# Short VectorE instructions with one operand in PSUM, in a kernel of two mixture layers

## The chip, the cores and the metric

The kernel runs on one core of a Trainium2 chip. The metric is the device time of one execution in microseconds (us); three executions of the kernel before are given.

## The reference

64 sequences of 64 rows of 256 numbers go through two layers in float32. In each, a sequence picks its own expert.

```
# layer 0: adapter of 64, 16 domains
hidden = gelu(x @ down_W.T + down_b)
hidden = hidden @ expert_W[domain].T + expert_b[domain] + domain_emb[domain]
x = layernorm(hidden @ up_W.T + up_b + x, eps=1e-5) * ln_gamma + ln_beta
# layer 1: 256 -> 1024 -> 256, 8 experts
h = gelu(x @ Wi[e] + bi[e])
r = h @ Wo[e] + bo[e] + x
y = (r - mean(r)) * rsqrt(var(r) + 1e-12) * gamma[e] + beta[e]
```

## The kernel before, in words

The sequences are sorted by their expert of layer 1 and taken two at a time, so that a pair fills 128 partitions and shares one expert; with padding there are 36 pairs. A loop of 40 steps (the middle 32 steps as 8 turns of a hardware loop with four steps each) runs them as a pipeline: in step t layer 0 of pair t begins, the first normalisation belongs to pair t-1, the transposes of y and the product with Wi to pair t-2, the inner gelu to t-3, and the product with Wo and the second normalisation to pair t-4.

Products keep float32 accuracy by splitting each operand into a high and a low part (yt_hi and yt_lo, ht_hi and ht_lo, two halves of wi_sb and wo_sb); three products are summed. ScalarE writes the high parts and VectorE the low ones: `low(0)` and `low(1)` (L728) make the two halves of ht_lo, `domains_low` (L738) the low part of z_parts.

GpSimd brings the weights of the experts one after another. For each it loads Wi and Wo twice, takes the negative of the rounded copy with a tensor_scalar over 128x2048 (`negate`, L458, twice for each of seven experts), and lets a DMA add the raw copy to that (L476 and L480). It runs ahead of the pairs and waits only where a place for weights is still in use (L469).

In a step VectorE does the two residual sums (L746 and L751, from PSUM ps_wo into PSUM ps_norm), the statistics (L756, L766, L771, L782), and yt_lo (L760). It subtracts the means and multiplies by gamma (L777, L792). Then it computes 1/sqrt(variance + eps) for both normalisations at once, on tensors of 128x2: a first guess by integer arithmetic on the bits (L797) and two rounds of improvement (L800 to L821). The nine instructions of this inverse root form a chain: each is linked, which means that it raises a semaphore s_norm and the next waits for it. Some longer work is put between them: L792 behind the first, low(0) behind L803, domains_low behind L810, low(1) behind L817. At last L827 writes y_sb, which TensorE's transposes L961 wait for, and L833 writes o_sb, which is stored.

Before the change all small tensors of the root lie in SBUF, each of its instructions with two tensors reads both from there, and eps is added as a tensor (L789).

TensorE's order in a step: bias row (L937), first half of the Wo product (L909, L910, L914), second half, up projection (L954, L955), transposes of y (L961), down projection (L970), transposes into ps_ht (L926), first half of the Wi product (L884, L885, L889), domain product (L990), second half. At the first of four steps each engine loads numbers from a table in SBUF into registers (`neighbours`).

Of the kernel before, what the change touches and what calls it, by code (L numbers as in the profile page):

```python
# [22 lines left out]
I32 = mybir.dt.int32  # L23
ALU = mybir.AluOpType
# [4 lines left out]
P = 128  # L29
NSEQ, SEQ, D = 64, 64, 256  # L30
# [20 lines left out]
ROOT_GUESS = (3.0 / 8.0) ** 0.2  # L51
ROOT_MAGIC = float(0x5F3759DF + round(np.log2(ROOT_GUESS) * 2 ** 23))
# [71 lines left out]
def bass_adapter_moe(nc, x, x_t, ids, sort_c, small, dom_w, ln_gamma, ln_beta, wi, wo, gamma, beta, out):  # L124
    with ExitStack() as ctx:
        def sb(name, shape, dt=F32):
            return ctx.enter_context(nc.sbuf_tensor(name, shape, dt))

        def psum(name, shape):
            return ctx.enter_context(nc.psum_tensor(name, shape, F32))  # L130

        def sem(name):
            return ctx.enter_context(nc.semaphore(name))
# [62 lines left out]
        o_sb = sb("o_sb", [P, RING, D])  # L196
        stats = sb("stats", [P, 2, 6])
        mv = sb("mv", [P, 2, 2])
        var = sb("var", [P, 2])
        eps = sb("eps", [P, 2])  # L200
        zero = sb("zero", [1, 1])
        tables_loaded = sb("tables_loaded", [1, 1])

# [1 line left out]
        parts_told = sb("parts_told", [1, 2 * NEXP])  # L205
        waited_dve = sb("waited_dve", [1, 1])
        guess = sb("guess", [P, 3, 2])
        square = sb("square", [P, 2, 2])
        by_var = sb("by_var", [P, 2])
        cubic = sb("cubic", [P, 2])  # L210
        by_half = sb("by_half", [P, 2])


        ps_wi = psum("ps_wi", [P, NHALF, BANK])
# [3 lines left out]
        ps_norm = psum("ps_norm", [P, BANK])  # L218
        ps_yt = psum("ps_yt", [P, BANK])

        sum0, sum1 = ps_norm[:, 0:D], ps_norm[:, D:2 * D]
        ps_place = ps_norm[0:NSEQ, 0:NEXP]
        ps_count = ps_yt[0:NEXP, 0:1]
# [79 lines left out]
        s_wo_read = sem("s_wo_read")  # L303
# [73 lines left out]
        def has(t, lag):  # L377

            return t is None or 0 <= t - lag < NPAIR
# [216 lines left out]
        def _(dve):  # L596
# [97 lines left out]


            nc.vector.memset(mv[:], 0.0).then_inc(s_o, 1)
            nc.vector.memset(by_half[:], 0.0).then_inc(s_wo_read, 1)
            for k in range(RING):

                nc.vector.memset(o_sb[0:1, k, 0:1], 0.0).then_inc(s_out[k], 1)  # L700
# [8 lines left out]
            def step(u, k, t):  # L709
# [4 lines left out]
                def linked(ins):  # L714

                    ins.then_inc(s_norm, 1)
                    done[0] += 1

                def wait_linked():

                    wait(dve, s_norm, (pair - 1) * NORM_STEPS + done[0])
# [64 lines left out]
                if has(t, LAG):  # L786
                    wait(dve, s_mean1, pair - LAG + 1)

                linked(nc.vector.tensor_tensor(var[:], mv[:, :, 1], eps[:], ALU.add))  # L789
                if has(t, LAG):  # L790
                    gamma_at = places[k] * D
                    nc.vector.scalar_tensor_tensor(sum1, sum1, mv[:, 0, 0:1], gamma_sb[:, ds(gamma_at, D)],  # L792
# [1 line left out]
                if drained:  # L794
                    low(1)
                wait_linked()
                linked(nc.vector.tensor_scalar(guess[:, 0, :].bitcast(I32), var[:].bitcast(I32), -0.5, ROOT_MAGIC,  # L797
                                               ALU.mult, ALU.add))
                wait_linked()
                linked(nc.vector.tensor_tensor(square[:, 0, :], guess[:, 0, :], guess[:, 0, :], ALU.mult))  # L800

                wait_linked()
                linked(nc.vector.tensor_tensor(by_var[:], square[:, 0, :], var[:], ALU.mult))  # L803
                if not drained:
                    low(0)
                wait_linked()
                linked(nc.vector.scalar_tensor_tensor(cubic[:], by_var[:], -10.0 / 3.0 * ROOT_GUESS ** 2,
                                                      by_var[:], ALU.add, ALU.mult))
                wait_linked()
                linked(nc.vector.scalar_tensor_tensor(guess[:, 1, :], cubic[:], 5.0 * ROOT_GUESS ** 4, guess[:, 0, :],  # L810
                                                      ALU.add, ALU.mult))
                domains_low()

                wait_linked()
                linked(nc.vector.tensor_tensor(square[:, 1, :], guess[:, 1, :], guess[:, 1, :], ALU.mult))
                wait_linked()
                linked(nc.vector.scalar_tensor_tensor(by_half[:], square[:, 1, :], -0.5, var[:], ALU.mult, ALU.mult))  # L817
                if not drained:
                    low(1)
                wait_linked()  # L820
                linked(nc.vector.scalar_tensor_tensor(guess[:, 2, :], by_half[:], 1.5, guess[:, 1, :],  # L821
                                                      ALU.add, ALU.mult))
                assert done[0] == NORM_STEPS
                wait_linked()
# [4 lines left out]
                if has(t, LAG):  # L829
# [4 lines left out]
                                                   ALU.mult, ALU.add).then_inc(s_o, 1)  # L834

            iterations(dve, step, 0, NPAIR + LAG, TURNS)

        @block.tensor
# [211 lines left out]
```

## Time and profile before

| | us |
|---|---|
| median of three executions | 333.36 |
| lowest, highest | 332.56, 335.92 |
| the profiled execution | 334.2 |
| its span | 332.5 |

The span is what the profile shows from the first instruction to the last; the execution's own time is 1.7 us longer. TensorE ran at full clock (mean granted clock 0.993). In the rows PE is TensorE's matmul, PEld its weight load, DVE is VectorE, ACT ScalarE, POOL GpSimd; L with a number is the line of the kernel. "Issue" is time in which an engine waited for nothing that the profile shows.

### The profile page before, as it was taken

What the parts mean: (1) busy time and instruction counts of PE and PEld (TensorE: products, weight loads), DVE (VectorE), ACT (ScalarE), POOL (GpSimd) and SP (SyncE); (2) the same over time, 40 slices, a digit from 0 to 9 for tenths busy, and PEclk for the clock granted to TensorE, in tenths of its full rate; (3) what the DMA queues carried; (4) which work ended last, traced back from release to release, by engine and by line L of the source; (5) the groups of instructions that cost most, each with busy time, mean ns of one, the idle gap of its engine ahead of it and who ended that gap; (6) DMA issues with size and microseconds to landing.
All of it is one profiled execution on the core that took longest, in us unless ns stands there. A gap on an engine that the chain in (4) does not pass through costs nothing.

```text
span 332.5 us, 9459 instructions
## 1 busy us (share of the span) xinstructions
PE 296.4 (89%) x2008; PEld 269.4 (81%) x2009; DVE 268.0 (81%) x914; ACT 226.9 (68%) x692; POOL 75.6 (23%) x100
## 2 busy tenths in 40 slices
PE   0637999999999999999889998999799999999990
PEld 0425899989998899899879987999699999999980
DVE  2677778888889888988977898788968888888865
ACT  1162877777777777777677777777767777777760
POOL 1205331433325151505332351205400000000000
PEclk9999999999999999999999999999999999999997
DMA  4858996999699979998996999678972222200101
GB/s 140 226 164 284 332 245 132 309 352 220 133 374 320 219 212 361 277 211 285 355 231 169 364 308 217 200 216 238 260 168 71 74 56 55 55 19 21 26 18 32
DMA packets 44575, 66.09 MB, mean 199 GB/s; under 512 B 5713, under 2 KB 36177, under 8 KB 42769
## 3 DMA queue, kind: packets, MB, share of 16 engines
q0 software_dynamic: 16320, 48.24, 53.6%
q1 hardware_dynamic: 27872, 17.37, 21.9%
q10 hardware_dynamic: 368, 0.33, 0.4%
q8 instruction: 5, 0.08, 0.1%
q14 instruction: 10, 0.07, 0.1%
HBM read 46.51 MB, written 4.72 MB: 154 GB/s over the span
## 4 chain that ended last, share of the span: by engine, by line
PE 74%; DVE 11%; issue 6%; DMA 5%; ACT 1%; POOL 1%; ACTq 0%; DVEq 0%; SPq 0%
PE ps_wo L914 9%; PE ps_wo L909 9%; PE ps_wi L884 9%; PE ps_wo L910 9%; PE ps_wi L885 9%; PE ps_wi L889 9%; PE ps_ht L926 8%; PE ps_l L970 4%; DMA wo_raw<-in_wo 3%; PE ps_yt L961 3%; PE ps_l L990 2%; DMA sort_sb<-in_sort_c 2%; DVE guess L821 2%; PE ps_wo L937 1%; PE ps_wo L954 1%
## 5 line engine op out<-in xcount | busy, mean ns | idle before, releaser
L542 ACT ACTIVATE ps_ht<-ps_ht,small_sb 128x128 f32<-128x128 f32 x288 | 80.0, 345 | 2.0 <-PE ps_ht L926 1.2
L909 PE MATMUL ps_wo<-wo_sb,ht_hi 128*128 x288 | 73.2, 286 | 0.3
L910 PE MATMUL ps_wo<-wo_sb,ht_hi 128*128 x288 | 72.5, 283 | 0.0
L884 PE MATMUL ps_wi<-wi_sb,yt_hi 128*128 x144 | 63.2, 439 | 0.0
L527 ACT ACTIVATE yt_hi<-ps_yt 128x256 fp32r<-128x256 f32 x36 | 13.8, 383 | 65.7 <-PE ps_yt L961 65.7
L885 PE MATMUL ps_wi<-wi_sb,yt_hi 128*128 x144 | 57.3, 398 | 0.0
L909 PEld LDWEIGHTS ps_wo<-wo_sb,ht_hi 128*128 128x128 f32 x288 | 54.9, 191 | 2.7 <-issue 1.2
L910 PEld LDWEIGHTS ps_wo<-wo_sb,ht_hi 128*128 128x128 f32 x288 | 55.0, 191 | 0.0
L728 DVE TENSOR_TENSOR ht_lo<-ps_ht,ht_hi 128x512 fp32r<-128x512 f32 x72 | 49.8, 691 | 3.3 <-ACT ht_hi L549 1.6
L914 PE MATMUL ps_wo<-wo_sb,ht_lo 128*128 x288 | 46.9, 285 | 1.1 <-DVE ht_lo L728 1.1
L889 PE MATMUL ps_wi<-wi_sb,yt_lo 128*128 x144 | 45.1, 394 | 0.0
L549 ACT ACTIVATE ht_hi<-ps_ht 128x512 fp32r<-128x512 f32 x72 | 42.5, 590 | 1.0
L914 PEld LDWEIGHTS ps_wo<-wo_sb,ht_lo 128*128 128x128 f32 x288 | 39.5, 191 | 2.1 <-DVE ht_lo L728 1.7
L561 ACT ACTIVATE h_sb<-ps_wi 128x512 f32<-128x512 f32 x72 | 39.1, 599 | 0.0
L926 PE MATMUL ps_ht<-small_sb,h_sb 128*128 128x128 f32 x288 | 37.3, 273 | 0.0
L746 DVE TENSOR_TENSOR ps_norm<-ps_wo,x_sb 128x256 f32<-128x256 f32 x36 | 15.6, 432 | 21.6 <-PE ps_wo L955 20.9
L889 PEld LDWEIGHTS ps_wi<-wi_sb,yt_lo 128*128 128x128 f32 x144 | 27.3, 190 | 6.6
L926 PEld LDWEIGHTS ps_ht<-small_sb,h_sb 128*128 128x128 f32 x288 | 32.6, 141 | 0.0
L884 PEld LDWEIGHTS ps_wi<-wi_sb,yt_hi 128*128 128x128 f32 x144 | 27.6, 191 | 3.3 <-issue 0.2
L885 PEld LDWEIGHTS ps_wi<-wi_sb,yt_hi 128*128 128x128 f32 x144 | 27.6, 192 | 3.3
L970 PE MATMUL ps_l<-xt_sb,small_sb 128*128 128x128 f32 x144 | 23.6, 289 | 3.5 <-DMA xt_sb<-in_x_t 3.5
L533 ACT ACTIVATE g_sb<-ps_l,small_sb 64x64 f32<-64x64 f32 x72 | 22.2, 309 | 5.7 <-PE ps_l L970 3.2
(139 smaller groups left out, 497.2 us busy)
## 6 DMA issues: line engine op xcount, KB each, us to landing
wi_raw<-in_wi POOLq DMA_DIRECT2D x8, 1024.0 KB, 5.7
wo_raw<-in_wo POOLq DMA_DIRECT2D x8, 1024.0 KB, 8.8
wi_sb<-in_wi POOLq DMA_DIRECT2D x7, 1024.0 KB, 10.5
wo_sb<-in_wo POOLq DMA_DIRECT2D x7, 1024.0 KB, 14.8
wi_sb<-wi_raw POOLq DMA_DIRECT2D x7, 1024.0 KB, 9.1
wo_sb<-wo_raw POOLq DMA_DIRECT2D x7, 1024.0 KB, 9.6
xt_sb<-in_x_t SPq DMA_DIRECT2D x72, 64.0 KB, 5.4
x_sb<-in_x SPq DMA_DIRECT2D x72, 64.0 KB, 5.8
```

Of the source, the lines that this page charges most:

```text
L542: last = nc.scalar.activation(ps_ht[:, n, cols], ps_ht[:, n, cols], ACT.Gelu, bias=bi_sb[:, ds(expert * NIC + (n * CPB + c), 1)])
L549: nc.scalar.activation(ht_hi[:, n * BANK:n * BANK + BANK], ps_ht[:, n, :], ACT.Copy).then_inc(s_hthi, 1)
L561: nc.scalar.activation(h_sb[:, n * BANK:n * BANK + BANK], ps_wi[:, n, :], ACT.Copy).then_inc(s_inner, 1)
L728: nc.vector.tensor_tensor(ht_lo[:, part], ps_ht[:, n, :], ht_hi[:, part], ALU.subtract).then_inc(s_htlo, 1)
L884: mm(o, yt_hi[:, rows], wi_sb[:, ds(at + (c * INNER + n * BANK), BANK)], start=(c == 0), stop=False)
L885: mm(o, yt_hi[:, rows], wi_sb[:, ds(at + (WSZ + c * INNER + n * BANK), BANK)], start=False, stop=False)
L889: last = mm(o, yt_lo[:, c * P:c * P + P], wi_sb[:, ds(at + (c * INNER + n * BANK), BANK)], start=False, stop=(c == NDC - 1))
L909: mm(o, ht_hi[:, c * P:c * P + P], wo_sb[:, ds(wo_at + c * D, D)], start=False, stop=False)
L910: mm(o, ht_hi[:, c * P:c * P + P], wo_sb[:, ds(wo_at + (WSZ + c * D), D)], start=False, stop=False)
L914: last = mm(o, ht_lo[:, c * P:c * P + P], wo_sb[:, ds(wo_at + c * D, D)], start=False, stop=(c == NIC - 1))
L926: last = nc.tensor.transpose(ps_ht[:, n, c * P:c * P + P], h_sb[:, at:at + P], ident)
L970: last = mm(ps_l0[:, 0:P], down_sb[:, c * 2 * A:(c + 1) * 2 * A], xt_sb[:, k, :, c, :], start=(c == 0), stop=(c == NDC - 1))
```

## The change

The small tensors eps, var, by_var, cubic and by_half move from SBUF to twelve free columns of ps_yt, the PSUM bank into which y is transposed. guess stays in SBUF. square, a tensor with two places, is replaced by by_guess in PSUM, which holds guess x var. The products are reordered so that each instruction with two tensors reads one from PSUM and one from SBUF. The product by_var is written twice, to PSUM and to SBUF (by_var_sb), by two instructions of which only the second is linked, since the next instruction needs it on both sides.

```diff
-        var = sb("var", [P, 2])
-        eps = sb("eps", [P, 2])
...
-        square = sb("square", [P, 2, 2])
-        by_var = sb("by_var", [P, 2])
-        cubic = sb("cubic", [P, 2])
-        by_half = sb("by_half", [P, 2])
+        by_var_sb = sb("by_var_sb", [P, 2])
...
+        root = ps_yt[:, D:D + 12].rearrange("p (n two) -> p n two", two=2)
+        eps, var, by_guess, by_var, cubic, by_half = [root[:, n, :] for n in range(6)]
...
-            nc.vector.memset(by_half[:], 0.0).then_inc(s_wo_read, 1)
+            nc.vector.memset(by_half, 0.0).then_inc(s_wo_read, 1)
...
-                linked(nc.vector.tensor_tensor(var[:], mv[:, :, 1], eps[:], ALU.add))
+                linked(nc.vector.tensor_tensor(var, mv[:, :, 1], eps, ALU.add))
...
-                linked(nc.vector.tensor_scalar(guess[:, 0, :].bitcast(I32), var[:].bitcast(I32), -0.5, ROOT_MAGIC,
+                linked(nc.vector.tensor_scalar(guess[:, 0, :].bitcast(I32), var.bitcast(I32), -0.5, ROOT_MAGIC,
                                                ALU.mult, ALU.add))
                 wait_linked()
-                linked(nc.vector.tensor_tensor(square[:, 0, :], guess[:, 0, :], guess[:, 0, :], ALU.mult))
+                linked(nc.vector.tensor_tensor(by_guess, guess[:, 0, :], var, ALU.mult))
 
                 wait_linked()
-                linked(nc.vector.tensor_tensor(by_var[:], square[:, 0, :], var[:], ALU.mult))
+                nc.vector.tensor_tensor(by_var, by_guess, guess[:, 0, :], ALU.mult)
+                linked(nc.vector.tensor_tensor(by_var_sb[:], by_guess, guess[:, 0, :], ALU.mult))
                 if not drained:
                     low(0)
                 wait_linked()
-                linked(nc.vector.scalar_tensor_tensor(cubic[:], by_var[:], -10.0 / 3.0 * ROOT_GUESS ** 2,
-                                                      by_var[:], ALU.add, ALU.mult))
+                linked(nc.vector.scalar_tensor_tensor(cubic, by_var, -10.0 / 3.0 * ROOT_GUESS ** 2,
+                                                      by_var_sb[:], ALU.add, ALU.mult))
                 wait_linked()
-                linked(nc.vector.scalar_tensor_tensor(guess[:, 1, :], cubic[:], 5.0 * ROOT_GUESS ** 4, guess[:, 0, :],
+                linked(nc.vector.scalar_tensor_tensor(guess[:, 1, :], cubic, 5.0 * ROOT_GUESS ** 4, guess[:, 0, :],
                                                       ALU.add, ALU.mult))
                 domains_low()
 
                 wait_linked()
-                linked(nc.vector.tensor_tensor(square[:, 1, :], guess[:, 1, :], guess[:, 1, :], ALU.mult))
+                linked(nc.vector.tensor_tensor(by_guess, guess[:, 1, :], var, ALU.mult))
                 wait_linked()
-                linked(nc.vector.scalar_tensor_tensor(by_half[:], square[:, 1, :], -0.5, var[:], ALU.mult, ALU.mult))
+                linked(nc.vector.scalar_tensor_tensor(by_half, by_guess, -0.5, guess[:, 1, :], ALU.mult, ALU.mult))
                 if not drained:
                     low(1)
                 wait_linked()
-                linked(nc.vector.scalar_tensor_tensor(guess[:, 2, :], by_half[:], 1.5, guess[:, 1, :],
+                linked(nc.vector.scalar_tensor_tensor(guess[:, 2, :], by_half, 1.5, guess[:, 1, :],
                                                       ALU.add, ALU.mult))
```

## Rows read from the trace of the kernel before

**Rows 1.** The page's shares: busy us, share of the span, instructions.

```profile
PE 296.4 (89%) x2008; PEld 269.4 (81%) x2009; DVE 268.0 (81%) x914; ACT 226.9 (68%) x692; POOL 75.6 (23%) x100
```

**Rows 2.** Waits of all engines: waiter, releaser, us in total, times, longest.

```profile
DVE ps_norm L746 <- PE ps_wo L955: 20.9, 28, 2.4
...
PE ps_wo L937 <- issue: 4.1, 4, 1.3
...
DVE var L789 <- DVE mv L782: 3.1, 5, 0.7
PE ps_yt L961 <- DVE y_sb L827: 2.9, 5, 1.1
...
DVE ht_lo L728 <- ACT ht_hi L549: 1.6, 10, 0.2
...
PE ps_wo L914 <- DVE ht_lo L728: 1.1, 2, 0.9
```

**Rows 3.** Timeline of TensorE (start us, us, instruction): step starts, two pairs.

```profile
100.07 1.04 PE L926 MATMUL ps_ht<-small_sb,h_sb 128*128 128x128 f32 x8
...
109.61 1.04 PE L926 MATMUL ps_ht<-small_sb,h_sb 128*128 128x128 f32 x8
...
282.74 1.04 PE L926 MATMUL ps_ht<-small_sb,h_sb 128*128 128x128 f32 x8
...
290.50 1.04 PE L926 MATMUL ps_ht<-small_sb,h_sb 128*128 128x128 f32 x8
```

**Rows 4.** Line L821 alone: duration in ns, min/median/max, first and last start.

```profile
L821 DVE SCALAR_TENSOR_TENSOR guess<-by_half,guess x39: 149/151/1647, 28.7 to 328.5; 128x2 f32<-128x2 f32 x39
```

**Rows 5.** Timeline of VectorE and GpSimd around two negations.

```profile
71.24 1.90 POOL L458 TENSOR_SCALAR wi_sb<-wi_sb 128x2048 fp32r<-128x2048 f32 x1 [9.36 <-DMA wi_sb<-in_wi]
...
71.76 1.40 DVE L807 SCALAR_TENSOR_TENSOR cubic<-by_var 128x2 f32<-128x2 f32 x1
...
106.31 1.90 POOL L458 TENSOR_SCALAR wo_sb<-wo_sb 128x2048 fp32r<-128x2048 f32 x1 [1.61 <-DMA wo_sb<-in_wo]
...
106.61 1.61 DVE L821 SCALAR_TENSOR_TENSOR guess<-by_half,guess 128x2 f32<-128x2 f32 x1
```

**Rows 6.** Timeline of VectorE and GpSimd around another negation.

```profile
76.16 1.89 POOL L458 TENSOR_SCALAR wo_sb<-wo_sb 128x2048 fp32r<-128x2048 f32 x1 [1.80 <-DMA wo_sb<-in_wo]
...
76.29 0.42 DVE L751 TENSOR_TENSOR ps_norm<-ps_wo,y_sb 128x256 f32<-128x256 f32 x1
...
76.96 0.41 DVE L760 TENSOR_TENSOR yt_lo<-ps_yt,yt_hi 128x256 fp32r<-128x256 f32 x1
```

**Rows 7.** Timeline of VectorE, an undisturbed step late in the loop.

```profile
290.09 0.43 DVE L746 TENSOR_TENSOR ps_norm<-ps_wo,x_sb 128x256 f32<-128x256 f32 x1 [0.60 <-PE ps_wo L955]
...
293.46 0.16 DVE L800 TENSOR_TENSOR square<-guess 128x2 f32<-128x2 f32 x1
293.66 0.16 DVE L803 TENSOR_TENSOR by_var<-square,var 128x2 f32<-128x2 f32 x1
293.76 0.69 DVE L728 TENSOR_TENSOR ht_lo<-ps_ht,ht_hi 128x512 fp32r<-128x512 f32 x1
...
295.59 0.69 DVE L728 TENSOR_TENSOR ht_lo<-ps_ht,ht_hi 128x512 fp32r<-128x512 f32 x1 [0.15 <-ACT ht_hi L549]
```

**Rows 8.** VectorE by line and shape: busy us, mean ns, idle before.

```profile
L746 DVE TENSOR_TENSOR ps_norm<-ps_wo,x_sb 128x256 f32<-128x256 f32 x36 | 15.6, 432 | 21.6 <-PE ps_wo L955 20.9
...
L760 DVE TENSOR_TENSOR yt_lo<-ps_yt,yt_hi 128x256 fp32r<-128x256 f32 x36 | 14.7, 408 | 0.4 <-ACT yt_hi L527 0.4
...
L641 DVE TENSOR_TENSOR picked<-ranks,is_exp 64x8 f32<-64x8 f32 x1 | 0.2, 160 | 0.1
...
L633 DVE TENSOR_TENSOR picked<-ps_norm,is_exp 64x8 f32<-64x8 f32 x1 | 0.2, 157 | 0.4 <-PE ps_norm L847 0.4
```

**Rows 9.** Timeline of VectorE, the last root.

```profile
326.49 0.16 DVE L789 TENSOR_TENSOR var<-mv,eps 128x2 f32<-128x2 f32 x1
...
328.78 0.48 DVE L833 SCALAR_TENSOR_TENSOR o_sb<-ps_norm,guess,beta_sb 128x256 f32<-128x256 f32 x1
```

## The prediction

> **What bounds the kernel now.** I read the shares of the engines first: TensorE is busy 89% of the span and VectorE 81% [rows 1], an average that hides where VectorE matters. The list of waits says more. VectorE ends most of its idle time waiting for TensorE's up projection (20.9 us in 28 of 36 steps), so in most steps TensorE sets the pace; but five times TensorE itself waits for VectorE's y_sb and twice for ht_lo [rows 2]. So the question is which steps those are.
>
> The starts of the transposes into ps_ht, one per step, give the length of a step: 7.76 to 7.78 us undisturbed, but 9.54 us for one [rows 3]. Read in the same way, five steps are longer without a gap in TensorE's own issue: starts at 76.32, 109.61, 166.49, 200.38 and 234.13 us, too long by 0.65, 1.76, 1.10, 1.08 and 0.86, in sum 5.45 us. Four more (at 141.86, 175.98, 209.95, 243.79) are too long by 1.13, 1.71, 1.79 and 1.88, and hold the "issue" gaps in front of L937 [rows 2]: the turn of the loop, where TensorE's sequencer loads its table numbers.
>
> The cause of the five is in VectorE's rows. A short instruction of the root takes 0.15 to 0.16 us, but 1.65 at worst in the row of L821 [rows 4]. Laid beside GpSimd's rows, such an instruction ends when GpSimd's negation ends: L807 from 71.76 for 1.40 us ends at 73.16, the negation at 73.14; L821 ends at 108.22, the negation at 108.21 [rows 5]. There are ten such instructions over 1 us and fourteen negations, of 1.89 to 1.93 us; each of the ten reads two SBUF tensors. During the negation at 76.16 VectorE ran L751 and L760, each with one PSUM and one SBUF operand, in 0.42 and 0.41 us, the usual time [rows 6]; L760 even writes to SBUF. So what is held is the second SBUF operand.
>
> **The change part by part.** *Removed: the holds.* Afterwards every instruction of the root with two tensors reads one from PSUM, as L751 and L760 do, so none should wait for a negation. That gives back at most 5.45 us: the other holds lie in steps in which VectorE had room, or in which TensorE was late by itself (the one at 137.00, inside the step with an issue gap). Of the 1.76 at 109.61 I take 1.60, since that step is followed by VectorE's own table load, which cost 0.17 and 0.19 us at the turns where VectorE was in step with TensorE and would cost it here too. Sum: 5.3 us.
>
> *Added: one instruction, by_var into both memories.* The two are not linked to each other. The nearest pair without a wait is L803 and L728, 0.10 us from start to start [rows 7]. Bounds: 0.08 (the overlap taken off the 0.16 of one) and 0.20 (one linked instruction from start to start); I take 0.10.
>
> *Changed: where operands lie.* Five linked instructions now write PSUM. The nearest rows for a PSUM output are 128x256: L746 writes PSUM in 432 ns, L760 SBUF in 408, both from one PSUM and one SBUF operand [rows 8]; 24 ns is the upper bound, nothing the lower, as they differ in the output's type too. I take 10 ns, 0.05 us in all. For a PSUM input of a short instruction: L633 (64x8, PSUM and SBUF) 157 ns, L641 (64x8, both SBUF) 160 [rows 8], so nothing, with a gain of 3 ns and a loss of 24 (that of the output) as ends. A root grows by 0.15 us, between 0.05 and 0.5.
>
> There is a rule that speaks against this: the Trainium skill, Perfetto Trace Analysis, section Optimizing Scalar/DVE Operations, puts a VectorE instruction's access overhead at some 60 ns on SBUF and 125 on PSUM. By that, nine instructions would cost an estimated 0.59 us more per root and the sum would be about 336 us. The rows of L633 and L641 do not show it at this size, though no row here shows a short output to PSUM.
>
> *Who pays the 0.15 us.* In an undisturbed step nobody: VectorE arrives 0.60 us early at L746 [rows 7] and waits 0.15 us for ScalarE ahead of the second ht_lo [rows 7]; that ht_lo, from 295.59 for 0.69 us, ends about 0.4 us before TensorE needs it, since a table load of 0.6 us (five idle times of 3.1 us in all [rows 2]) delays TensorE by only 0.07 to 0.19. At the five turns where VectorE's table load is not hidden, the 0.15 is paid: 0.75 us. At the ends it is paid in full: two roots in the drain (the last from 326.49 to the output at 328.78 [rows 9]), and in the ramp one and a third: 3.3 x 0.15 = 0.5 us. Together 1.25 us.
>
> *Moved: the phase of the loop's turns against the weights.* Nothing moves in a queue, but TensorE gets earlier while GpSimd's chain of weight loads mostly keeps its times. The gap in front of L937 occurs at the turns at 137, 170, 204 and 238 us, while an adding transfer (raw weights into the negated ones) is in flight, and not at 72 and 104, where none is. The turn at 137 moves to about 134.7, just behind the issue of such a transfer at 134.0, so its 1.13 us may go in part; the others stay inside one. I take 0.7 us of gain, bounds 1.4 and, if other turns fall into it, a loss (below). The scratch shares its bank with the y transposes, but these wait for y_sb, behind the root, and the root follows yt_lo; no new wait arises. The memsets that moved cost nothing.
>
> **Sum.** The profiled execution took 334.2 us (span 332.5), 0.84 above the median of 333.36. 334.2 - 5.3 - 0.7 + 1.25 = 329.45, so 329.4 us: 1.4% under its own time, 1.2% under the median. If the profiled execution was merely slow by its 0.84, the same sum gives 328.6.
>
> **Rivals.** *A, PSUM is dear on short instructions (slower).* VectorE bounds the step once nine instructions and the extra one use up 0.60 us: from (0.60 - 0.10) / 9 = 56 ns each. At 72 ns, three times the 24 above, a root grows by 0.75: 0.15 us in some 26 steady steps (3.9), about 0.67 more at five turns (3.3) and 2.5 at the ends: 9.7 less 5.3, so 338.6 us. For it: no short PSUM output in the trace. Against it: rows 8.
>
> *B, the gain is given back at the loop's turns.* TensorE, earlier by up to 5 us, meets adding transfers at one or two more turns (those at 72 and 104 are free now), at 1.7 us each as at 170 to 238: 334.2 - 5.3 + 1.25 + 1.7 or 3.4, so 331.8 to 333.5 us. For it: the gaps are the largest losses left. Against it: the first two turns come before any adding transfer of their period even when earlier.
>
> *C, the change doesn't do what it says.* A short output or an input beside PSUM is held after all: the holds stay and 334.2 + 1.25 = 335.4 us. Against it: rows 6.
>
> **How the numbers follow.** Chances: forecast 0.63, B 0.21, A 0.09, C 0.04, the rest for what I have not thought of. The forecast's own range is 327.2 (329.4 less the 0.84, the other 0.7 of the turns and 0.7 of cost not paid) to 331.5 (no gain at the turns, and a root dearer by 0.3 us). To hold 8 in 10 it takes in B: 327.0 to 333.5. About 1% is what a measurement of this kernel can tell from no change: under 330.0 is faster. Two thirds to four fifths of the forecast lie there, the rest and nearly all of B within 1%, A mostly above: faster 0.52, same 0.39, slower 0.09.
>
> **What would show it.** Right: no instruction of the root over 0.25 us, none that ends with a negation; five long steps back near 7.78; TensorE's wait for y_sb under 0.5 us; 39 more VectorE instructions; VectorE's idle time ahead of L746 at about 0.45 us in undisturbed steps. Wrong on the price: short instructions over 0.20 us throughout, or steps of 7.9 us and more at the end of the loop, where there are no weights. B: gaps in front of L937 at the first two turns. The prediction is wrong if PSUM costs above 56 ns each, if holds remain, or if more turns stall.

## The result, and the profile after

The changed kernel takes 325.86 us in the median of four executions (323.39 to 331.11), the kernel before 333.71 beside it (four executions, 332.56 to 335.92). The medians differ by 7.85 us, a ratio of 0.976, where 4.0 under the median was forecast (329.4, range 327.0 to 333.5). The time lies below the range. A ratio of 0.968 (95% interval 0.962 to 0.975), or 10.5 us, is that of the two short executions of the changed kernel alone, 323.39 and 323.48, to all four of before. The profiled execution of the changed kernel is one of the longer ones: it took 328.23 us (span 326.5), two others took 323.4 and the fourth 331.11, and a fifth, on record beside these four, 323.37; this spread turns out to be part of the answer.

The page's shares of the engines and the chain that ended last, after the change:

```profile
PE 295.6 (91%) x2008; PEld 270.2 (83%) x2009; DVE 256.7 (79%) x953; ACT 226.9 (69%) x692; POOL 75.5 (23%) x100
...
PE 87%; DVE 5%; DMA 4%; issue 2%; SPq 1%; ACT 0%; DVEq 0%
```

Beside [rows 1], TensorE's work is the same; VectorE has 39 instructions more and is still busy 11.3 us less. The list of waits after (waiter, releaser, us in total, times, longest):

```profile
DVE ps_norm L743 <- PE ps_wo L953: 25.1, 33, 4.2
...
DVE ps_yt L786 <- DVE mv L779: 4.9, 8, 0.7
...
PE ps_wo L935 <- issue: 3.0, 2, 1.6
...
PE ps_yt L959 <- DVE y_sb L825: 0.5, 2, 0.3
```

Beside [rows 2]: TensorE's wait for y_sb went from 2.9 us in five steps to 0.5 in two, so VectorE no longer holds TensorE up, and VectorE now waits for TensorE in 33 steps instead of 28. The "issue" gaps at the loop's turn are still there, fewer but longer: two of up to 1.6 us (L935 is the old L937).

The timeline of VectorE and GpSimd, after, during a negation (start us, us):

```profile
68.69 1.90 POOL L455 TENSOR_SCALAR wi_sb<-wi_sb 128x2048 fp32r<-128x2048 f32 x1 [7.99 <-DMA wi_sb<-in_wi]
...
69.00 0.17 DVE L786 TENSOR_TENSOR ps_yt<-mv,ps_yt 128x2 f32<-128x2 f32 x1
...
69.62 0.15 DVE L794 TENSOR_SCALAR guess<-ps_yt 128x2 int32<-128x2 int32 x1
69.81 0.17 DVE L797 TENSOR_TENSOR ps_yt<-guess,ps_yt 128x2 f32<-128x2 f32 x1
70.01 0.17 DVE L800 TENSOR_TENSOR ps_yt<-ps_yt,guess 128x2 f32<-128x2 f32 x1
70.08 0.15 DVE L801 TENSOR_TENSOR by_var_sb<-ps_yt,guess 128x2 f32<-128x2 f32 x1
```

Five instructions of the root run within the 1.90 us of this negation at their usual length; in [rows 5] one instruction took 1.40 or 1.61 us under the same circumstances. In the whole execution no instruction of the root is over 0.25 us. VectorE by line and shape, after (busy us, mean ns, idle before), where the means were 160 to 256 ns in the kernel before:

```profile
L800 DVE TENSOR_TENSOR ps_yt<-ps_yt,guess 128x2 f32<-128x2 f32 x39 | 6.6, 169 | 1.3
...
L786 DVE TENSOR_TENSOR ps_yt<-mv,ps_yt 128x2 f32<-128x2 f32 x39 | 6.4, 165 | 5.9 <-DVE mv L779 4.9
...
L819 DVE SCALAR_TENSOR_TENSOR guess<-ps_yt,guess 128x2 f32<-128x2 f32 x39 | 5.9, 150 | 0.1
L801 DVE TENSOR_TENSOR by_var_sb<-ps_yt,guess 128x2 f32<-128x2 f32 x39 | 5.8, 149 | 0.0
```

So a short instruction that writes PSUM takes 159 to 169 ns in the mean (six lines), one that reads PSUM and writes SBUF 149 to 159 (four lines); before, the medians of the nine lines were 151 to 161. VectorE's timeline after, in an undisturbed step and at the last root:

```profile
291.53 0.43 DVE L743 TENSOR_TENSOR ps_norm<-ps_wo,x_sb 128x256 f32<-128x256 f32 x1 [0.60 <-PE ps_wo L953]
...
294.88 0.17 DVE L797 TENSOR_TENSOR ps_yt<-guess,ps_yt 128x2 f32<-128x2 f32 x1
295.08 0.17 DVE L800 TENSOR_TENSOR ps_yt<-ps_yt,guess 128x2 f32<-128x2 f32 x1
295.16 0.15 DVE L801 TENSOR_TENSOR by_var_sb<-ps_yt,guess 128x2 f32<-128x2 f32 x1
295.23 0.68 DVE L725 TENSOR_TENSOR ht_lo<-ps_ht,ht_hi 128x512 fp32r<-128x512 f32 x1
...
320.46 0.17 DVE L786 TENSOR_TENSOR ps_yt<-mv,ps_yt 128x2 f32<-128x2 f32 x1
...
322.81 0.48 DVE L831 SCALAR_TENSOR_TENSOR o_sb<-ps_norm,guess,beta_sb 128x256 f32<-128x256 f32 x1
```

The added instruction starts 0.08 us behind its twin, and ht_lo 0.07 behind that, where it was 0.10 in [rows 7]: 0.05 more. The last root takes 2.35 us from its start to o_sb, 2.29 in [rows 9]: a root is 0.06 us dearer, and VectorE is as early at L743 as before (0.60 us).

What is left at the loop's turns shows in the timeline of TensorE and GpSimd after, around one of them:

```profile
193.40 0.92 POOL L473 DMA_DIRECT2D wi_sb<-wi_raw  x1 [0.31 <-POOL wi_sb L455]
...
198.19 0.36 PE L935 MATMUL ps_wo<-bo_sb,hot_sb 128*128 128x256 f32 x1 [1.44 <-issue]
198.49 0.87 POOL L477 DMA_DIRECT2D wo_sb<-wo_raw  x1 [0.31 <-POOL wo_sb L455]
...
204.05 1.04 PE L924 MATMUL ps_ht<-small_sb,h_sb 128*128 128x128 f32 x8
```

An adding transfer was issued 4.8 us ahead of L935, which comes 1.44 us late. The trace holds the load of the table numbers itself, as an instruction of TensorE's sequencer (PEldq; durations in ns, min/median/max, then the start):

```profile
L336 PEldq TENSOR_LOAD <-idx x1: 2814/2814/2814, 194.9 to 194.9; - x1
```

It takes 2.81 us here and 2.93 at the turn at 233 us, and 0.82 to 0.84 at the other turns of the loop.

By the starts of the transposes, as in [rows 3], these two late turns add 3.56 and 2.18 us to their steps in this execution, and the turns at 134 and 165 us under 0.1 each. The step behind the turn at 165 is 0.69 too long: ScalarE's own table load takes 3.79 us there, from 165.32, instead of 0.92 undisturbed, and the next yt_hi starts 0.84 us behind its transposes instead of 0.04. That is 6.4 us in all; in the profiled execution of before four late turns cost 1.13, 1.71, 1.79 and 1.88, or 6.5. So in these two executions the turns gave nothing.

All excess over 32 steps of 7.78 is 12.6 us before and 7.5 after. Of the 6.0 us between the two spans, 5.2 are thus in the steps. 1.2 lie ahead of them: the first transposes start at 35.51 us instead of 36.70, and TensorE's first instruction, behind two loads and ahead of any root, already 0.57 earlier. 0.4 are lost behind them: 0.13 behind the last transposes, and 0.23 in one step of the drain, for a reason that stays open.

Taken off the spans the excess leaves 319.9 and 319.0 us, so an execution of 323.4 us (span 321.7) has room for only some 2.7 us of it: in such executions the turns must have been nearly free. That is worked out by subtraction; no such execution of this kernel was profiled.

### The profile page after: what moved, and what is told of

Its sections match the earlier page's. It is cut to its first block, busy times and chain, and to the rows that moved or that the text cites. A ratio compares the mean times of both kernels' runs of the same rounds, so it can differ in the third digit from the quotient of the medians.

```text
span 326.5 us, 9498 instructions
## 1 busy us (share of the span) xinstructions
PE 295.6 (91%) x2008; PEld 270.2 (83%) x2009; DVE 256.7 (79%) x953; ACT 226.9 (69%) x692; POOL 75.5 (23%) x100
## 4 chain that ended last, share of the span: by engine, by line
PE 87%; DVE 5%; DMA 4%; issue 2%; SPq 1%; ACT 0%; DVEq 0%
PE ps_wo L907 11%; PE ps_wo L912 11%; PE ps_wo L908 10%; PE ps_wi L882 10%; PE ps_wi L883 10%; PE ps_wi L887 10%; PE ps_ht L924 10%; PE ps_l L968 5%; PE ps_yt L959 3%; PE ps_l L988 3%; DMA xt_sb<-in_x_t 2%; DMA sort_sb<-in_sort_c 2%; PE ps_wo L935 1%; PE ps_wo L952 1%; PE ps_wo L953 1%
## 5 line engine op out<-in xcount | busy, mean ns | idle before, releaser
L907 PE MATMUL ps_wo<-wo_sb,ht_hi 128*128 x288 | 74.1, 289 | 0.2
L908 PE MATMUL ps_wo<-wo_sb,ht_hi 128*128 x288 | 73.5, 286 | 0.0
L907 PEld LDWEIGHTS ps_wo<-wo_sb,ht_hi 128*128 128x128 f32 x288 | 55.6, 193 | 2.6 <-issue 1.0
L908 PEld LDWEIGHTS ps_wo<-wo_sb,ht_hi 128*128 128x128 f32 x288 | 55.7, 194 | 0.0
L743 DVE TENSOR_TENSOR ps_norm<-ps_wo,x_sb 128x256 f32<-128x256 f32 x36 | 15.6, 433 | 25.5 <-PE ps_wo L953 25.1
L968 PE MATMUL ps_l<-xt_sb,small_sb 128*128 128x128 f32 x144 | 23.5, 288 | 3.5 <-DMA xt_sb<-in_x_t 3.5
```

The lines of the kernel that those rows point to most:

```text
L907: mm(o, ht_hi[:, c * P:c * P + P], wo_sb[:, ds(wo_at + c * D, D)], start=False, stop=False)
L908: mm(o, ht_hi[:, c * P:c * P + P], wo_sb[:, ds(wo_at + (WSZ + c * D), D)], start=False, stop=False)
L968: last = mm(ps_l0[:, 0:P], down_sb[:, c * 2 * A:(c + 1) * 2 * A], xt_sb[:, k, :, c, :], start=(c == 0), stop=(c == NDC - 1))
```

## Experiments

**The theories.** Theory 1: the surplus over the forecast comes from the turns of TensorE's loop, which are late when an adding transfer has been in flight for some 3 us; removing the holds puts TensorE ahead of GpSimd's chain, so that turns escape. Theory 2: the gaps at the turns follow from VectorE's holds shortly before. A third possibility is that the holds were simply worth more than the sum said. "Adding transfers" are the two DMAs per expert that add raw weights to the negated ones (L476 and L480 of before).

**1. Both kernels without the adding transfers.** From the second expert on the low half of the weights then lacks the raw part, so the output is not the reference's. It leaves the change alone with the holds.

```diff
-                pool.dma_start(place(wi_sb, r, 1), wi_raw[:], accum_op=ALU.add).then_inc(s_wi_sum, 16)
...
-                pool.dma_start(place(wo_sb, r, 1), wo_raw[:], accum_op=ALU.add).then_inc(s_wo_sum, 16)
-                pool.wait_ge(s_wi_sum, 16 * r)
...
-                pool.wait_ge(s_wo_sum, 16 * r)
```

The kernel before: 

> The kernel before with the transfers that add the raw weights to the negated ones left out (experts two to eight then lack the low half of their weights, so the output is not the reference's). It is half of a pair: both kernels without these transfers show what the change brings when no turn of the loop can be slowed by them. Theory 1 (turns of the loop are late while such a transfer is in flight; the rest of the change is the holds): no gap in front of L937, holds in place, so the kernel loses its 6.5 us of turns: 326.5 to 328. Theory 2 (gaps follow from VectorE's holds a step or two before): holds are in place, so some gaps stay, 330 to 333.

The changed one: 

> The changed kernel without the adding transfers (same omission). Theory 1: no hold and no gap, 321 to 323; the difference to the kernel before without them is 4 to 5.5 us, the holds alone, as the prediction's first term has it, less what a dearer root costs. If the change gains about 8 to 10 us here as well, the surplus over the forecast does not come from the turns of the loop, and theory 1 falls as the reason for it.

The changed kernel itself, on the same chip: 

> The changed kernel, unaltered, on the same chip as the three others. Theory 1: between 323 and 329 us, the low times where its last two turns pass ahead of the adding transfers, the high ones where they meet them; against the kernel with the later chain 0 to 4 us slower. If it stays at 328 in all executions, the times of 323 were a matter of the other chip.

Measured on one chip: before 333.17 (11 executions, 328.7 to 336.19), before without the transfers 326.79 (326.06 to 328.12), after 324.3 (322.27 to 327.1), after without them 321.53 (321.38 to 322.58). In neither profile without them is there a gap at a turn. The root's last instruction (L821 in [rows 4]) in the two kernels without adding transfers, durations min/median/max in ns, first before, then after:

```profile
L817 DVE SCALAR_TENSOR_TENSOR guess<-by_half,guess x39: 149/151/1694, 27.5 to 320.9; 128x2 f32<-128x2 f32 x39
```

```profile
L815 DVE SCALAR_TENSOR_TENSOR guess<-ps_yt,guess x39: 148/149/160, 27.7 to 315.8; 128x2 f32<-128x2 f32 x39
```

This divides the gain. Without the transfers the change brings 326.79 - 321.53 = 5.3 us. The adding transfers cost the kernel before 6.4 us and the changed one 2.8, so 3.6 of the 8.9 us gained on this chip come from that side. By the spread of the executions, the 5.3 can be off by some 1.2 us and the 3.6 by some 2 (both estimates). The third possibility explains the smaller part: the sum had 4.05 us for this side of the change, 5.3 for the holds less 1.25 for the price. That the 5.3 measured equals the 5.3 of the holds is partly chance, since other instructions are held here: twelve of the root, for 0.76 to 1.90 us. In the two profiles 32 steps are 6.8 and 0.5 us too long, and the kernel before gets 0.8 us of that back by an earlier start of its steps and 0.4 in the drain. What the transfers cost here includes anything they do, not the turns only. The profiled execution of the changed kernel is its longest here, 327.1, and has gaps of 2.6 us at two turns; the other five take 322.3 to 324.7.

**2. One operand back in SBUF.** Only eps returns to SBUF, so that L787 alone reads mv and eps there.

```diff
-                linked(nc.vector.tensor_tensor(var, mv[:, :, 1], eps, ALU.add))
+                linked(nc.vector.tensor_tensor(var, mv[:, :, 1], eps_sb[:], ALU.add))
```

> The changed kernel with eps back in SBUF, so that one instruction of the root, the sum mv + eps, reads two SBUF tensors again and the others none. If the second SBUF operand is what GpSimd's negation holds: two to five of its 39 instances take 0.5 to 1.8 us and end with a negation, no other instruction of the root does, and the time is 0 to 2 us above the changed kernel. If it is something else in the short instructions' old form (their place or their chain): no instance over 0.25 us.

One execution: 331.05 us. Four of the 39 L787 are held (0.45 to 1.82 us), and no other instruction of the root. Two of the four, in the timeline of VectorE and GpSimd:

```profile
100.65 1.90 POOL L456 TENSOR_SCALAR wi_sb<-wi_sb 128x2048 fp32r<-128x2048 f32 x1 [8.52 <-DMA wi_sb<-in_wi]
100.74 1.82 DVE L787 TENSOR_TENSOR ps_yt<-mv,eps_sb 128x2 f32<-128x2 f32 x1
...
196.19 1.92 POOL L456 TENSOR_SCALAR wo_sb<-wo_sb 128x2048 fp32r<-128x2048 f32 x1 [1.45 <-DMA wo_sb<-in_wo]
...
197.62 0.51 DVE L787 TENSOR_TENSOR ps_yt<-mv,eps_sb 128x2 f32<-128x2 f32 x1
```

They end with the negations, at 102.56 beside 102.55 and at 198.13 beside 198.11, although L787 writes to PSUM. So of an instruction with two tensors the second SBUF operand is what is held, as the prediction read from [rows 5, 6]. The Trainium skill, SBUF — State Buffer, section Who interferes with whom, says that a VectorE instruction with two SBUF inputs contends with a GpSimd instruction that reads SBUF, and one with at most one such input, outside the 2-port perf modes, does not; for instructions with two tensors the trace agrees.

That does not cover every hold. L797 of before, a tensor_scalar, reads a single SBUF tensor and writes SBUF. None of the ten holds that the prediction counts is one of it, but it was held 1.77 us in the kernel before with the spread loads of experiment 4, and once for 1.41 in experiment 1:

```profile
37.03 1.90 POOL L458 TENSOR_SCALAR wi_sb<-wi_sb 128x2048 fp32r<-128x2048 f32 x1 [8.60 <-DMA wi_sb<-in_wi]
37.18 1.77 DVE L797 TENSOR_SCALAR guess<-var 128x2 int32<-128x2 int32 x1
```

The changed kernel is rid of this one too, as its L794 reads PSUM (0.15 us within the negation at 68.69).

**3. Is it the holds before a turn that make it late?** Four linked VectorE memsets of ht_lo ahead of the loop put the changed kernel's loop later against the weights' chain, without any hold; the second kernel leaves out the adding transfers as well.

```diff
+            for _ in range(4):
+                link(nc.vector.memset(ht_lo[:].bitcast(F32), 0.0))
             nc.vector.memset(mv[:], 0.0).then_inc(s_o, 1)
```

> The changed kernel with four linked VectorE memsets of 128x1024 (about 1.1 us each, 4.4 in all) ahead of the loop, so that every step comes later against the chain of weight loads, about as late as in the kernel before; no holds arise. Theory 1: the gaps in front of L937 come back at the turns of steps 16, 20, 24 and 28 (over 0.5 us each, 4 us in all), and the time is 323.4 + 4.4 + 5 to 6, so 332 to 334 us. Theory 2: no gaps, 323.4 + 4.4, so 327 to 328.5 us.

Without adding transfers: 

> The changed kernel made late by four VectorE memsets, with the adding transfers left out (for seven of the experts the low halves of the weights stay the negated copy, so its numbers are not the reference's; loads and negations remain). With those transfers the late kernel took 340.9 us and had issue gaps of 8.3 us at six turns. Theory 1: the gaps fall under 1 us and the time to 326 to 329 us. Rival (any weight traffic, or lateness alone, makes the gaps): gaps stay at 6 us or more, 337 us or more.

The late loop takes 340.92 us (339.34 to 342.22; ratio to before 1.023, 1.018 to 1.028), more than the 332 to 334 that theory 1 expected; without adding transfers 326.6 (325.68 to 326.8, on another chip). TensorE's wait and the first late turn of the late loop, in the list of waits and in the timeline:

```profile
PE ps_wo L937 <- issue: 8.3, 6, 1.6
```

```profile
39.76 0.93 POOL L473 DMA_DIRECT2D wi_sb<-wi_raw  x1 [0.31 <-POOL wi_sb L455]
...
44.68 0.88 POOL L477 DMA_DIRECT2D wo_sb<-wo_raw  x1 [0.31 <-POOL wo_sb L455]
...
45.27 0.36 PE L937 MATMUL ps_wo<-bo_sb,hot_sb 128*128 128x256 f32 x1 [1.25 <-issue]
```

Six turns are late with not one hold in the kernel: theory 2 falls. Without the transfers no gap is left, and the time is 14.3 us lower. Plain loads of weights do not make a turn late. Around two turns of the second kernel, at 169.52 and 200.68 us, they move 385 and 362 GB/s, and TensorE has no gap (us of the stretch, busy us of TensorE first, GB/s last):

```profile
167.50:170.50 3.00, 3.00 (x19) 2.59 (x18) 2.71 (x14) 2.94 (x11) 0.00 (x0) 1.00 1.03 385
198.70:201.70 3.00, 3.00 (x19) 2.60 (x18) 2.70 (x14) 2.94 (x11) 0.00 (x0) 1.00 1.01 362
```

About 5 us of the 340.92 are the memsets (326.6 against the 321.53 of experiment 1, both without the transfers, on two chips); the rest of the loss is that all turns with weights in flight now meet the transfers.

**4. What of the turn is delayed?** At a turn TensorE goes back to the loop's start and loads six table numbers. In "spread" kernels two numbers are loaded at the end of each of the three steps before, here in its core:

```diff
+                if k > 0 and (t is None or t < NPAIR):
+                    load_codes((u + 1) * RING + CODE, 2 * (k - 1), 2)
```

(table theory: this load is what the transfers delay). In "written out" ones there is no way back (way-back theory: the branch is what they delay):

```diff
-            iterations(pe, step, 0, NPAIR + LAG, TURNS)
+            for t in range(NPAIR + LAG):
+                step(t // RING, t % RING, t)
```

First came the spread load alone, in the kernel before and in the changed one, and then the loop written out in the changed one:

> The kernel before, with TensorE's six table numbers loaded two at a time at the ends of the three steps ahead of the turn of the loop, in place of all six at the turn; nothing else changes. Theory 1 (the gaps in front of L937 are the table load, slow while an adding transfer of weights is in flight, and the change moved the turns out of those transfers): the issue gaps, 4.1 us in four turns of before, fall under 0.5 us, and 334.2 us goes to 327.5 to 329; the ten holds by the negation stay. Theory 2 (the gaps follow from VectorE's holds in the steps before them): the gaps stay at about 4 us and the time within 1 us of before.

> The changed kernel with the same spread table load. Theory 1: no issue gap in front of L937 is left in any run, 321.5 to 323.5 us, and beside the kernel before with the spread load it is 4 to 5.5 us faster, what the holds alone cost. Theory 2: nothing changes against the changed kernel (323.4 in its best runs, 328.2 in the profiled one).

> The changed kernel with TensorE's loop written out, 40 steps one after another, the table load of six numbers still at each fourth step; no branch back. If the gap is the table load: gaps as in the changed kernel, 323 to 331 us. If it is the way back to the loop's first instruction: no gaps in front of L935, 321.5 to 324 us.

Before with spread loads: 330.05 us (10 executions; ratio 0.990, 0.986 to 0.993), with gaps of 0.8 us in all for 4.1, and nine instructions still held to the end of a negation: less than expected, but a gain of 3.1 by the turns alone. After with spread loads: 325.4 (322.17 to 328.02), three gaps of 0.4 to 0.6, where none and at most 323.5 was expected. After written out: 324.0 (323.22 to 327.95), one gap of 0.79, but also 1.52 us in front of L968 for an xt_sb that came late. In these three the phase of the turns moves too, so they don't tell which half of the turn counts. The late loop does, since all its turns meet the transfers; on one chip, unaltered, spread, written out, and both:

> The kernel with the late loop, unaltered, on the same chip as the three others: 339 to 342 as before, gaps of 7 to 9 us in six turns, by either theory. A lower time would say that chips differ in this, and the three others are then compared with this run alone.

> The kernel with the late loop (340.92, gaps of 8.3 us in six turns) with TensorE's six table numbers loaded two at a time at the ends of the three steps before the turn; the way back to the loop's start is kept. Table theory (the load of the numbers is what the transfers delay): gaps under 1.5 us in sum, 328 to 331. Way-back theory (the branch to the loop's start is what they delay): gaps stay above 6 us, 337 to 341.

> The kernel with the late loop with TensorE's 40 steps written out, the six table numbers still loaded in one go at every fourth step. Table theory: gaps stay above 6 us, 337 to 341. Way-back theory: gaps under 1.5 us in sum, 328 to 331. Each a part: 332 to 336 in this run and in the one with the spread loads.

> The kernel with the late loop with both: steps written out and table numbers loaded two at a time. Both theories: no gap over 0.3 us in front of the bias row, 326 to 328, near the 326.6 of the late loop without adding transfers. If gaps remain here, a third thing is delayed by the transfers, such as the fetching of the instructions themselves.

They took 342.65, 333.0, 333.39 and 331.04 us. TensorE's waits in front of the bias row, in the same order, from the four lists:

```profile
PE ps_wo L937 <- issue: 8.9, 7, 1.8
```

```profile
PE ps_wo L946 <- issue: 2.3, 5, 0.6
```

```profile
PE ps_wo L937 <- issue: 3.9, 7, 0.9
```

```profile
PE ps_wo L946 <- issue: 0.2, 1, 0.2
```

By the gaps neither theory alone holds: spreading the load and writing out the loop each remove more than half of them, and it takes both to remove them. The trace tells more, as it has the load (L336, in `neighbours`) and the branch (L368) themselves, here in the unaltered late loop and then in the late loop without adding transfers:

```profile
L336 PEldq TENSOR_LOAD <-idx x8: 816/2866/3212, 43.4 to 278.8; - x8
...
L368 PEldq COMPARE_BRANCH  x8: 76/208/234, 76.6 to 309.6; - x8
```

```profile
L336 PEldq TENSOR_LOAD <-idx x8: 816/824/844, 42.8 to 261.3; - x8
...
L368 PEldq COMPARE_BRANCH  x8: 76/208/234, 73.9 to 292.1; - x8
```

The transfers stretch the load from 0.82 us to as much as 3.2, and leave the branch as it was. So the table theory is right about what is delayed. Writing out the loop helps by a constant: the load stays slow (median 2.5 us), but begins 2.2 to 2.4 us ahead of the end of the queued products, where with the way back it begins 1.8 to 1.9 us ahead of it, and the bias row follows its end by 0.3 us instead of 0.5. In the spread kernel the last two numbers are loaded right ahead of the branch, in 1.4 to 1.9 us instead of 0.54. In the profiles of all kernels with adding transfers, a load that begins 0.9 to 6.1 us behind the issue of one takes 1.3 to 3.2 us, and one that begins more than 8 us behind it 0.5 to 1.0.

The time follows (9.7, 9.3 and 11.6 us), but stays 4.4 us above the late loop without adding transfers: with both, ten steps are still 0.4 to 0.8 us too long, with hardly a gap. ScalarE's own load takes 2.6 to 3.6 us at these seven turns, where it takes 0.91 without the transfers; whether that delays these steps is open. The Trainium skill, Runtime: NRT & Kernel Launch, section Instruction fetch mechanics, says that loading a register, there from HBM, costs some 200 ns, and that a taken branch can force a fetch of its target. Here six numbers come from SBUF and take 0.82 us undisturbed, 0.14 us each; the runs show that the price depends on the adding transfers, and no branch that takes longer with them.

**5. Moving the chain instead of the loop.** Extra GpSimd passes over 128x2048, ahead of a negation, put the weights' chain later, so that turns fall ahead of the transfers. The two kernels differ in the passes at the eighth expert, three or one:

```diff
+                for _ in range({3: 2, 7: 3}.get(r, 0)):
+                    pauses[0] += 1
+                    nc.gpsimd.tensor_scalar(pause_sb[:], place(wi_sb, r, 0).bitcast(F32), -1.0, 1.0,
+                                            ALU.mult, ALU.mult).then_inc(s_pause, 1)
+                    pool.wait_ge(s_pause, pauses[0])
                 negate(wi_sb, r, 2 * r - 1)
```

With three passes, and beside it the unaltered changed kernel on that chip:

> The changed kernel with two more GpSimd passes over 128x2048 (1.9 us each, into a scratch tile) ahead of the negation for the fourth expert and three for the eighth, so that the adding transfers start after the turns of steps 12 to 28 and not before them; weights still arrive before they are used. Theory 1: no issue gap over 0.3 us, all executions within 321.5 to 324 us, median 2 to 4 us under the changed kernel's. Rival (gaps are not tied to these transfers): same median and spread as the changed kernel.

> The changed kernel itself, unchanged, to see more of its executions (323.4 to 331.1 us so far). Theory 1 (gaps at the loop's turns while an adding transfer is in flight): the times differ by what the turns of steps 16 to 28 lose; in an execution near 323.4 the gaps in front of L935 are under 1.5 us in all, in one of 328 they are 3 us and more. Rival (the spread comes from something else, as the start or the clock): gaps alike in both.

With one pass, on the chip of experiment 1:

> The changed kernel with two extra GpSimd passes ahead of the fourth expert's negation and one ahead of the eighth's, so that the weights' chain runs 4 and then 6 us later and the turns of the loop fall ahead of the adding transfers. Theory 1: no gap over 0.5 us in front of L935 in any execution and no step waiting for weights; 322 to 324, with less spread between executions than the unchanged kernel has. Rival (turns are late by themselves, whatever is in flight): gaps as in the changed kernel, 326 to 328.

With three passes 325.9 us (324.23 to 328.83): no gap at a turn, but one step 2.14 us too long, since the eighth expert's weights now came too late. The unaltered kernel there took 328.38 (326.99 to 329.86), before 333.35: a ratio of 0.987 (0.982 to 0.991), 5.0 us. With one pass 323.16, all six executions between 322.86 and 323.44, where the unaltered one beside it spreads from 322.27 to 327.1. Timelines of TensorE and GpSimd at the last turn with weights in flight, first with the pass, then the unaltered kernel on the same chip:

```profile
227.67 0.28 PE L943 MATMUL ps_wo<-bo_sb,hot_sb 128*128 128x256 f32 x1
...
231.67 0.92 POOL L481 DMA_DIRECT2D wi_sb<-wi_raw  x1 [0.30 <-POOL wi_sb L457]
```

```profile
226.26 0.92 POOL L473 DMA_DIRECT2D wi_sb<-wi_raw  x1 [0.31 <-POOL wi_sb L455]
...
231.77 0.35 PE L935 MATMUL ps_wo<-bo_sb,hot_sb 128*128 128x256 f32 x1 [1.30 <-issue]
```

The turn that comes 4.0 us ahead of the transfer is on time; the one 5.5 us behind it is 1.30 late. This is the best version of those with the whole computation: 1.1 us under the changed kernel's median, which the spread of that one does not let one call certain, and six executions within 0.6 us, the profiled one without a gap, suggest that gap-free ones are now the rule. In that profile every load of TensorE's table within the loop takes 0.82 to 0.85 us.

## Why the prediction was wrong

**What bounds the kernel, and the holds: right.** The five long steps of the forecast are within 0.2 us of 7.78 again; no root instruction is held; the wait for y_sb is 0.5 us. With the adding transfers out of the way, the change is worth 5.3 us, where the first term and the price together made 4.05.

**The price of PSUM: mis-sized, 1.25 us forecast.** A root grew by 0.06 us, not 0.15: the second by_var costs 0.05 (0.10 taken), and a PSUM output at most 9 ns over the 160 of before. VectorE's lead at L743 stayed at 0.60 us. So 0.06 x 3.3, or 0.2 us, is paid at the ends by the root, and nothing measurable at the turns. Rival A falls. The rule of the Trainium skill, Perfetto Trace Analysis, section Optimizing Scalar/DVE Operations, of 60 ns against 125 is not borne out by the profile after: 149 to 169 ns in the means above, and the measurement decides.

**"Moved: the phase of the loop's turns against the weights": this step failed.** It took 0.7 us, with 1.4 as the bound of a gain. The step had the cause right (a transfer in flight at the turn) and took the phase of one execution for that of the kernel. Which turns meet a transfer differs between executions and chips: the change from the adding transfers' side is 3.6 us on the chip of experiment 1; by the same subtraction of 5.3 it is 2.6 in the first comparison (7.85), and -0.3 on the first chip of experiment 5 (5.0). The 1.9 us by which 2.6 exceeds 0.7, and the 1.2 of price that does not show in the 5.3, are the 3.1 between 7.85 and the 4.75 that the sum gave on the profiled execution's own time. This split is rough: the first comparison rests on four executions between 323.4 and 331.1, and the kernel before spreads as widely (325.95 to 337.62 in 25 executions beside the last four runs of experiment 4).

For the profiled execution alone the sum missed by 1.2 us (329.45 for 328.23), which is about what the start took less. Its 32 steps gained 5.2 us where 5.25 was forecast (5.3 and 0.7, less 0.75 at the turns), but that is luck: the turns gave nothing, and their price was not paid.

The bound was too narrow for a reason that could be read: the steps with late turns were 6.5 us too long before, so all of it was at stake and not one turn of four. Nor is the place of the turn what counts, but that of its load, which begins some 1.8 us earlier. At the first of the late turns of before it began at 135.15 us, 1.2 us behind the issue at 133.97:

```profile
L339 PEldq TENSOR_LOAD <-idx x1: 1876/1876/1876, 135.1 to 135.1; - x1
```

In the profile after, the loads of the first two of these turns begin 1.4 and 0.6 us ahead of the issue, at 131.88 and 163.01 us, and take 0.82 us: both turns are free. A TensorE that is earlier by some 3 us and more can thus free a turn wholly.

**Rival B** named the mechanism for the other sign: on the first chip of experiment 5 the turns that are still late cost, by the subtraction above, what four cost before, and the gain is only that of the holds. Its place was wrong, as it expected gaps at the first two turns; none came there. Rival C falls with the profile after, in which no instruction of the root is held.

## What to carry to other kernels

When a stall goes away, everything behind it moves against whatever runs on its own schedule; count the whole of the losses that depend on that meeting as what may change, in both directions, instead of one event in the direction expected. To measure an edit whose gain mixes with such meetings, compare both kernels with the other party left out: that gave 5.3 us with a spread of 1 to 2 us, where the whole kernels gave 5.0 to 8.9. Look at the sequencer's own instructions, too: here their durations name the half of the turn that is delayed. And where times of one kernel spread over several us, look for a meeting by chance that a small delay can settle.

## What the hardware showed

Adding transfers issued by GpSimd, in flight at a turn of TensorE's loop, stretch its table load from 0.82 to as much as 3.2 us and so delay the turn by up to 1.8; in the late loop this and what follows cost 14 us. They slow small transfers too: x_sb and xt_sb, 64 KB each, land 5.8 and 5.4 us after their issue in the median of the kernel before, and 2.7 and 2.0 without adding transfers.

A gap can be paid twice. After the 1.44 us gap at 198 us the granted clock fell. Busy time of each engine after the change, by stretch, the granted clock behind POOL's column:

```profile
192.00:198.20 6.20, 4.76 (x31) 3.91 (x29) 5.39 (x21) 5.58 (x19) 3.89 (x3) 1.00 1.24 302
198.20:200.00 1.80, 1.70 (x9) 1.50 (x10) 1.23 (x4) 0.54 (x2) 0.87 (x1) 0.79 1.08 225
200.00:202.00 2.00, 2.00 (x11) 2.00 (x10) 0.00 (x0) 0.00 (x0) 0.00 (x0) 0.50 0.96 211
202.00:204.00 2.00, 2.00 (x16) 2.00 (x16) 0.32 (x1) 0.19 (x1) 0.09 (x1) 0.83 1.15 252
```

At 0.50 TensorE runs at 1.2 GHz, while VectorE and ScalarE have nothing to do, and the step became 3.56 us too long. The gap of 1.57 us at 233 us brought no such fall (2.18 us), so the length of the gap alone does not tell.
